# Ids of three banks laid in runs with gaps, Gram units and z's split moved, in a DLRM tower kernel

## The chip, the cores and the metric

One core of one Trainium2 chip runs the kernel. The metric is the device time of one launch in microseconds (us), the median of several runs; lower is better. Engines: TensorE (PE in the profile; PEld its weight loads), VectorE (DVE), ScalarE (ACT), GpSimd (POOL), and SyncE (SP), which here only issues DMAs; SPq, ACTq and POOLq are DMA issues of those engines.

## The reference, cut to what matters

2048 samples have one id each in 27 embedding tables (width 128). Ten tables have 1000 rows, the others 1250, 12500 or 125000. The 27 vectors of a sample are multiplied with each other (351 products of pairs), 16 dense features are appended, and three layers follow.

```
e = jnp.stack([tbl_0[ids[:, 0]], ..., tbl_26[ids[:, 26]]], axis=1)      # 2048 x 27 x 128
xactions = jnp.einsum('bfd,bgd->bfg', e, e)
z = xactions[:, _TRIL_I, _TRIL_J]                                      # 351 pairs
h = jnp.concatenate([z, dense_ctx], axis=1)
h = jnp.maximum(h @ W_top1 + b_top1, 0.0)                              # 367 -> 512
h = jnp.maximum(h @ W_top2 + b_top2, 0.0)                              # 512 -> 256
y = h @ W_top3                                                         # 256 -> 1
```

## The kernel before

The samples are worked in 8 blocks of 256, block 0 to block 7. Tables reach the core's memory in two ways.

**Gathered tables.** 16 tables are gathered from HBM by GpSimd's indirect DMAs, one DMA per table and half block (128 samples), 32 a block (`gather`, L387; in block 0 three more tables, 38 DMAs). They land in `emb`. TensorE transposes four of them at a time (`turn(b, h, g)`, L423, h the half, g the group) into a bank `p_turn`, and ScalarE copies that into `emb_t` (L624). A gather of block b+1 waits until the group that it overwrites was turned for block b, so GpSimd can work up to one block ahead.

**Picked tables.** 11 small tables stay in the core's memory, split into a high and a low part (`parts`, `large_parts`). A row is picked by a matmul with a one-hot: VectorE compares the ids of two tables for 256 samples each (`ids_wide`, uint16, 512 wide) with the row numbers of one chunk of 125 rows (`make`, L789) and writes a one-hot of 512 fp32r values; TensorE multiplies it with that chunk (`pick`, L447, four matmuls a chunk, two where the bank has one table). Six "banks" w = 0..5: banks 0 to 4 hold two tables of 1000 rows (8 chunks), bank 5 one table of 1250 rows (10 chunks, 256 wide). A block has 50 compares. There are four one-hot buffers (`ONEHOTS`), so compare number m waits for chunk m-4 to be used.

**Gram units.** `grams(b, v)` (L462), four a block, each 64 samples: 64 small matmuls (128 records in the trace) that form all pair products; ScalarE copies each unit out (L643), SyncE stores the block's four to HBM (`store_gram`, L312, L313) after the last of them, and reads the pairs back in the layout of layer 1 (`load_z`: `load_pairs`, L253, three chunks c of 4 DMAs, with the dense features). ScalarE makes the high part of z (`high_of_z`), VectorE the low part (`low_of_z`, L806), and TensorE runs `layer1`, `layer2`, `layer3` for block b-1 inside step b.

**Order.** Every engine has its own list of work, written out by hand, and runs it strictly in order, with semaphores between the engines. `first_step` does block 0 and the picks of block 1; `step(b)`, b = 1..6, turns and multiplies block b, picks block b+1 and runs the layers of block b-1; `last_step` has the turns and Gram units of block 7 and the layers of block 6, `last_layers` those of block 7. In the profile step b begins with `turn(b, 0, 0)`: step 1 at 82.73 us, the last step at 340.84 us.

SyncE's list in a step: `load_z(b-1)`, then the ids of block b+2 for banks 0 to 4 (each after its last compare for block b+1), then the store of block b, then the ids of bank 5.

## Time and profile before

| | before |
|---|---|
| median of 3 runs | 398.38 us (396.65 to 399.42) |
| the profiled execution | 395.85 us, span 393.9 us |
| TensorE busy | 335.2 us (85%) |
| GpSimd busy | 277.1 us (70%) |
| VectorE busy | 202.5 us (51%) |
| ScalarE busy | 157.9 us (40%) |
| chain that ended last | POOL 57%, issue 19%, PE 11%, DVE 5%, DMA 5% |

The span is from the first to the last instruction; the execution's own time is 1.95 us longer. "Issue" is time in which an engine waited for nothing that the profile shows. A matmul's end is modelled, so TensorE's busy share is not its share of peak.

### The profile page before, as it was taken

To read this page: it belongs to the slowest core of one execution; us is meant where nothing else is said; L and a number is where in the kernel's file an instruction comes from. 1 tells how busy PE (TensorE), PEld (TensorE's weight loads), DVE (VectorE), ACT (ScalarE), POOL (GpSimd) and SP (SyncE) were. 2 spreads that over 40 slices of the span, in tenths; PEclk is the share of its full clock that TensorE was granted. 3 is DMA by queue.
4 is the path that set the end of the run, shared out by engine and by line. 5 is a ranking of instruction groups with operands and counts; after the bars stand their busy time and mean duration, and the time that the engine had idled before them with its cause. 6 is when DMAs were issued, how large, how long until landed. Compare 5 with 4: busy or idle time off the path is not lost.

```text
span 393.9 us, 14062 instructions
## 1 busy us (share of the span) xinstructions
PE 335.2 (85%) x6290; PEld 316.2 (80%) x6290; DVE 202.5 (51%) x467; ACT 157.9 (40%) x266; POOL 277.1 (70%) x274
## 2 busy tenths in 40 slices
PE   0768887679899999999999999997999999863686
PEld 0758777569799988999898989897999889743676
DVE  3688569447534764477445854475447644200211
ACT  2361444223363445433452345343534355421514
POOL 6887778777777777777777777777777777771200
PEclk9998999859899999999999999999999999975689
DMA  6995344453322533254322642253325311341400
GB/s 165 248 236 123 94 117 144 146 186 93 94 69 69 195 87 102 66 177 99 110 68 91 180 110 57 68 197 99 90 70 180 93 53 55 130 139 31 157 18 1
DMA packets 33925, 44.35 MB, mean 113 GB/s; under 512 B 19051, under 2 KB 25832, under 8 KB 33866
## 3 DMA queue, kind: packets, MB, share of 16 engines
q1 hardware_dynamic: 24834, 26.04, 22.5%
q0 software_dynamic: 8512, 17.31, 16.3%
q8 instruction: 49, 0.80, 0.8%
q10 hardware_dynamic: 520, 0.12, 0.1%
q14 instruction: 10, 0.08, 0.1%
HBM read 32.94 MB, written 10.49 MB: 110 GB/s over the span
## 4 chain that ended last, share of the span: by engine, by line
POOL 57%; issue 19%; PE 11%; DVE 5%; DMA 5%; ACT 2%; ACTq 1%; SPq 1%
POOL emb L387 57%; PE p_pick L447 5%; DMA work<-in_tbl 4%; DVE onehot L789 2%; DVE parts L795 2%; PE p_mlp L468 2%; PE p_gram L462 1%; ACTq L253 1%; PE p_turn L489 1%; PE p_pick L468 1%; DMA emb<-in_tbl,idx 1%; ACT parts L609 1%; PE p_mlp L505 1%; PE p_gram L468 1%; PE p_turn L423 0%
## 5 line engine op out<-in xcount | busy, mean ns | idle before, releaser
L387 POOL DMA_INDIRECT emb<-in_tbl,idx x262 | 273.8, 1045 | 80.7 <-issue 79.0
L789 DVE TENSOR_SCALAR onehot<-ids_wide,row_no 125x512 fp32r<-125x512 uint16 (+1 forms) x382 | 162.8, 478 | 66.8 <-PE p_pick L447 61.1
L447 PE MATMUL p_pick<-onehot,parts 125*128 125x256 f32 x1248 | 165.7, 290 | 28.6 <-DVE parts L795 17.6
L447 PEld LDWEIGHTS p_pick<-onehot,parts 125*128 125x128 f32 x1248 | 155.8, 197 | 31.8 <-issue 17.0
L618 ACT ACTIVATE emb_t<-p_pick 128x512 f32<-128x512 f32 (+1 forms) x46 | 40.1, 873 | 85.6 <-PE p_pick L447 85.6
L462 PE MATMUL p_gram<-emb_t 128*27 128x27 f32 x4096 | 57.4, 198 | 11.0 <-issue 5.3
L462 PEld LDWEIGHTS p_gram<-emb_t 128*27 128x27 f32 x4096 | 47.6, 109 | 22.3 <-issue 13.6
L624 ACT ACTIVATE emb_t<-p_turn 128x512 f32<-128x512 f32 x64 | 46.1, 726 | 40.5 <-PE p_turn L423 40.5
L423 PE MATMUL p_turn<-ident,emb 128*128 128x128 f32 x256 | 40.6, 284 | 6.9 <-DMA emb<-in_tbl,idx 6.4
L643 ACT ACTIVATE work<-p_gram 128x432 f32<-128x432 f32 x32 | 17.0, 532 | 53.8 <-PE p_gram L462 51.1
L812 DVE TENSOR_TENSOR hid_parts<-work,hid_parts 128x256 fp32r<-128x256 f32 x32 | 13.6, 425 | 46.4 <-ACT hid_parts L667 46.4
L423 PEld LDWEIGHTS p_turn<-ident,emb 128*128 128x128 f32 x256 | 30.0, 145 | 8.5 <-DMA emb<-in_tbl,idx 7.2
L468 PE MATMUL p_mlp<-z_parts,w_parts 117*128 117x256 f32 (+2 forms) x252 | 34.8, 294 | 2.2 <-DVE z_parts L806 2.1
L806 DVE TENSOR_TENSOR z_parts<-work,z_parts 117x256 fp32r<-117x256 f32 (+2 forms) x24 | 9.0, 423 | 51.8 <-ACT z_parts L655 51.8
L468 PEld LDWEIGHTS p_mlp<-z_parts,w_parts 117*128 117x128 f32 (+2 forms) x252 | 32.2, 198 | 2.8 <-DVE z_parts L806 2.2
L447 PE MATMUL p_pick<-onehot,large_parts 125*128 125x256 f32 x140 | 21.7, 298 | 4.0 <-DVE onehot L789 2.3
L489 PE MATMUL p_mlp<-hid_parts,w_parts 128*128 128x256 f32 x168 | 21.3, 282 | 1.5 <-DVE hid_parts L812 1.5
L447 PEld LDWEIGHTS p_pick<-onehot,large_parts 125*128 125x128 f32 x140 | 18.1, 191 | 5.2 <-DVE onehot L789 2.7
L489 PEld LDWEIGHTS p_mlp<-hid_parts,w_parts 128*128 128x128 f32 x168 | 20.5, 188 | 1.7 <-DVE hid_parts L812 1.7
L664 ACT ACTIVATE work<-p_mlp,b_sb 128x256 f32<-128x256 f32 x28 | 13.3, 475 | 8.4 <-PE p_mlp L468 7.4
L667 ACT ACTIVATE hid_parts<-work 128x256 fp32r<-128x256 f32 x32 | 13.4, 418 | 1.0
L609 ACT ACTIVATE parts<-work 125x1024 fp32r<-125x1024 f32 x8 | 8.5, 1056 | 12.5 <-DMA work<-in_tbl 12.5
(38 smaller groups left out, 86.9 us busy)
## 6 DMA issues: line engine op xcount, KB each, us to landing
gram_dram<-work SPq DMA_DIRECT2D x8, 864.0 KB
ids_wide<-in_ids_p SPq DMA_DIRECT2D x39, 128.0 KB, 3.3
work<-in_tbl SPq DMA_DIRECT2D x9, 480.0 KB
emb<-in_tbl,idx POOLq DMA_INDIRECT x262, 3.0
gram_dram<-work SPq DMA_DIRECT2D x8, 416.0 KB
work<-gram_dram SPq DMA_DIRECT2D x88, 29.2 KB
emb<-in_tbl SPq DMA_DIRECT2D x2, 480.0 KB
work<-in_w_pairs SPq DMA_DIRECT2D x3, 234.0 KB
```

The source lines that it names most:

```text
L387: pool.indirect_dma_start(emb[:, h, slot], None, tables[f], bass.IndirectOffsetOnAxis(idx[:, b, h, at:at + 1], 0),).then_inc(landed, 16)
L423: last = pe.transpose(p_turn[r % 2][:, k * P:(k + 1) * P], emb[:, h, g * GROUP + k], ident[:])
L447: last = pe.matmul(p_pick[w % 2][:, cols], rows, onehot[:, hot, cols], start=c == 0 and part == 0 and n == tables_of(w)[0], stop=c == CHUN ...
L462: last = pe.matmul(p_gram[v % 2][32 * q:32 * q + F, k * F:(k + 1) * F], e, e, start=True, stop=True)
L468: last = pe.matmul(bank[:, 0:BLOCK], w1_parts[0:ZK[c], wp, c, n * P:(n + 1) * P], z_parts[0:ZK[c], zp, c], start=c == 0 and wp == zp == 0, ...
L489: last = pe.matmul(bank[:, 0:BLOCK], w2_parts[:, wp, n, m * P:(m + 1) * P], hid1_parts[:, hp, n], start=n == 0 and wp == hp == 0, stop=n = ...
L618: act.activation(embeddings(b % 2, NG + n[0], len(n), 0, BLOCK), p_pick[w % 2][:, 0:width(w)].rearrange("p (n s) -> p s n", s=BLOCK), ACT. ...
L624: act.activation(embeddings(b % 2, g * GROUP, GROUP, h * P, P), p_turn[turns_done(b, h, g) % 2][:].rearrange("p (k s) -> p s k", k=GROUP), ...
L643: act.activation(columns, p_gram[v % 2][:, 0:FILL * F].rearrange("p (k f) -> p f k", f=F), ACT.Copy).then_inc(gram_copied, 1)
L667: act.activation(hid1_parts[:, 0, n], hid[:, n % 2], ACT.Copy).then_inc(hid1_high, 1)
L789: dve.tensor_scalar(onehot[:, made % ONEHOTS, 0:width(w)], ids_wide[0:ROWS, w, 0:width(w)], row_no[0:ROWS, number:number + 1], None, ALU.i ...
L812: dve.tensor_tensor(hid1_parts[:, 1, n], hid[:, n % 2], hid1_parts[:, 0, n].bitcast(f32), ALU.subtract).then_inc(hid1_split, 1)
```

## The change

The ids of a bank are laid on the host in `runs` runs of `run` ids with one unused id behind each run. Banks 0 to 2 keep one run of 512. Banks 3 and 4 have three runs of 171 (512 ids and one spare), bank 5 three of 87 (256 and five spare). A compare of banks 3 and 4 reads 3 x 171 ids, the gaps skipped, and writes one run of 513 values; one of bank 5 writes 261. TensorE reads the same 512 or 256 of them as before. A one-hot buffer is 513 values long instead of 512.

In a step, the Gram units move on TensorE and, with them, their copies on ScalarE; the low part of z moves behind the second half of bank 3's compares on VectorE. In the last step ScalarE issues the four pair loads of z's last chunk for block 6, which SyncE issued before.

```
+IDS = [(1, 2 * BLOCK, 0)] * 3 + [(3, 171, 1)] * 2 + [(3, 87, 5)]
+IDS_WIDE = 3 * (171 + 1)
...
-        ids_wide = sb("ids_wide", [P, PBANKS, 2 * BLOCK], u16)
+        ids_wide = sb("ids_wide", [P, PBANKS, IDS_WIDE], u16)
-        onehot = sb("onehot", [ROWS, ONEHOTS, 2 * BLOCK], f32r)
+        onehot = sb("onehot", [ROWS, ONEHOTS, 2 * BLOCK + 1], f32r)
...
             def load_wide(b, w):
-                n = tables_of(w)
-                sp.dma_start(ids_wide[:, w, 0:width(w)],
-                             ids_p[b:b + 1, n[0]:n[-1] + 1].rearrange("o n s -> o (n s)")
-                             .broadcast_to([P, width(w)])).then_inc(wide_in[w], 16)
+                runs, run, _ = IDS[w]
+                n = runs * (run + 1)
+                sp.dma_start(ids_wide[:, w, 0:n], ids_p[b:b + 1, w, 0:n].broadcast_to([P, n]))\
+                    .then_inc(wide_in[w], 16)
...
                 for c in range(ZCHUNKS):
                     if c == 1:
                         sp.wait_ge(wrap_stored, (b + 1) * 16)
-                    load_pairs(sp, b % 2, c, z_in[c])
+                    if not (b == LAST - 1 and c == ZCHUNKS - 1):
+                        load_pairs(sp, b % 2, c, z_in[c])
                     if DROWS[c]:
                         load_dense(b, c)
...
                 turn(b, 1, 0)
-                grams(b, 0)
                 pick(b + 1, 3, early)
                 turn(b, 1, 1)
+                grams(b, 0)
                 pick(b + 1, 3, late)
-                grams(b, 1)
                 layer1(b - 1, range(0, 2))
                 turn(b, 1, 2)
                 layer1(b - 1, range(2, N1))
+                grams(b, 1)
                 pick(b + 1, 4, early)
                 turn(b, 1, 3)
                 pick(b + 1, 4, late)
+                grams(b, 2)
                 layer2(b - 1)
-                grams(b, 2)
+                grams(b, 3)
                 pick(b + 1, 5, ahead)
                 layer3(b - 1)
                 pick(b + 1, 5, rest)
-                grams(b, 3)
...
                 copy_turned(LAST, 1, 0)
+                act.wait_ge(z_split, (LAST - 1) * ZCHUNKS)
+                act.wait_ge(gram_stored, LAST * 16)
+                act.wait_ge(wrap_stored, LAST * 16)
+                load_pairs(act, (LAST - 1) % 2, 2, z_in[2])
                 copy_turned(LAST, 1, 1)
...
-                    dve.tensor_scalar(onehot[:, made % ONEHOTS, 0:width(w)], ids_wide[0:ROWS, w, 0:width(w)],
+                    runs, run, _ = IDS[w]
+                    ids = bass.AP(ids_wide, w * IDS_WIDE, [[PBANKS * IDS_WIDE, ROWS], [run + 1, runs], [1, run]])
+                    dve.tensor_scalar(onehot[:, made % ONEHOTS, 0:runs * run], ids,
                                       row_no[0:ROWS, number:number + 1], None, ALU.is_equal)\
...
-                make(b + 1, 3, early)
+                make(b + 1, 3, all_of[3])
                 low_of_z(b - 1)
-                make(b + 1, 3, late)
                 make(b + 1, 4, early)
...
+    for w, (runs, run, spare) in enumerate(IDS):
+        ids = low[:, PICKED[2 * w:2 * w + 2]].reshape(BLOCKS, BLOCK, -1).transpose(0, 2, 1).reshape(BLOCKS, -1)
+        ids = _np.pad(ids, ((0, 0), (0, spare))).reshape(BLOCKS, runs, run)
+        wide[:, w, 0:runs * (run + 1)] = _np.pad(ids, ((0, 0), (0, 0), (0, 1))).reshape(BLOCKS, -1)
```

The cut pieces are, in order: the constants, the buffers, SyncE's loads, TensorE's `step(b)`, ScalarE's `last_step()`, VectorE's `make` and its `step(b)`, and the layout on the host. ScalarE's `step(b)` moves `copy_gram` in the same way as TensorE's moves `grams`.

**TensorE, the middle of a step**, from `turn(b, 1, 0)` on (p_turn: transposes; p_gram: a Gram unit; p_pick with parts: half of bank 3 or 4; p_mlp with z_parts: half of layer 1). Before:

```order
L423 MATMUL p_turn<-ident,emb 128x128 x4
L462 MATMUL p_gram<-emb_t 27x27 x64
L447 MATMUL p_pick<-onehot,parts 128x256 x16
L423 MATMUL p_turn<-ident,emb 128x128 x4
L447 MATMUL p_pick<-onehot,parts 128x256 x16
L462 MATMUL p_gram<-emb_t 27x27 x64
L468 MATMUL p_mlp<-z_parts,w_parts 128x256 x18
L423 MATMUL p_turn<-ident,emb 128x128 x4
L468 MATMUL p_mlp<-z_parts,w_parts 128x256 x18
```

Here each of the first two Gram units follows a transpose group or bank 3 at once, ahead of layer 1. Now:

```order
L428 MATMUL p_turn<-ident,emb 128x128 x4
L452 MATMUL p_pick<-onehot,parts 128x256 x16
L428 MATMUL p_turn<-ident,emb 128x128 x4
L467 MATMUL p_gram<-emb_t 27x27 x64
L452 MATMUL p_pick<-onehot,parts 128x256 x16
L473 MATMUL p_mlp<-z_parts,w_parts 128x256 x18
L428 MATMUL p_turn<-ident,emb 128x128 x4
L473 MATMUL p_mlp<-z_parts,w_parts 128x256 x18
L467 MATMUL p_gram<-emb_t 27x27 x64
```

The first Gram unit stands behind half of bank 3 and a transpose group, the second behind layer 1.

**TensorE, the end of a step**, from the second half of bank 4 to the first transposes of the next step (p_mlp with hid_parts: layer 2; p_pick with large_parts: half of bank 5). Before:

```order
L447 MATMUL p_pick<-onehot,parts 128x256 x16
L489 MATMUL p_mlp<-hid_parts,w_parts 128x256 x24
L462 MATMUL p_gram<-emb_t 27x27 x64
L447 MATMUL p_pick<-onehot,large_parts 128x256 x10
L505 MATMUL p_mlp<-w_sb,work 128x1 x4
L447 MATMUL p_pick<-onehot,large_parts 128x256 x10
L462 MATMUL p_gram<-emb_t 27x27 x64
L423 MATMUL p_turn<-ident,emb 128x128 x4
```

Here the fourth unit is the last work of the step. Now:

```order
L452 MATMUL p_pick<-onehot,parts 128x256 x16
L467 MATMUL p_gram<-emb_t 27x27 x64
L494 MATMUL p_mlp<-hid_parts,w_parts 128x256 x24
L467 MATMUL p_gram<-emb_t 27x27 x64
L452 MATMUL p_pick<-onehot,large_parts 128x256 x10
L510 MATMUL p_mlp<-w_sb,work 128x1 x4
L452 MATMUL p_pick<-onehot,large_parts 128x256 x10
L428 MATMUL p_turn<-ident,emb 128x128 x4
```

The third unit stands ahead of layer 2, and the fourth behind it and ahead of bank 5, so the block's store can begin before bank 5 is picked.

**VectorE, one step**, from bank 0's compares on (z_parts: the low part of z; hid_parts: that of layer 1's result). Before:

```order
L789 TENSOR_SCALAR onehot<-ids_wide,row_no 125x512 x28
L806 TENSOR_TENSOR z_parts<-work,z_parts 117x256
L806 TENSOR_TENSOR z_parts<-work,z_parts 122x256
L806 TENSOR_TENSOR z_parts<-work,z_parts 128x256
L789 TENSOR_SCALAR onehot<-ids_wide,row_no 125x512 x8
L812 TENSOR_TENSOR hid_parts<-work,hid_parts 128x256 x4
L789 TENSOR_SCALAR onehot<-ids_wide,row_no 125x512 x4
L789 TENSOR_SCALAR onehot<-ids_wide,row_no 125x256 x9
```

The 28 compares are 24 of banks 0 to 2 and the first four of bank 3. Now:

```order
L800 TENSOR_SCALAR onehot<-ids_wide,row_no 125x512 x24
L800 TENSOR_SCALAR onehot<-ids_wide,row_no 125x513 x8
L817 TENSOR_TENSOR z_parts<-work,z_parts 117x256
L817 TENSOR_TENSOR z_parts<-work,z_parts 122x256
L817 TENSOR_TENSOR z_parts<-work,z_parts 128x256
L800 TENSOR_SCALAR onehot<-ids_wide,row_no 125x513 x4
L823 TENSOR_TENSOR hid_parts<-work,hid_parts 128x256 x4
L800 TENSOR_SCALAR onehot<-ids_wide,row_no 125x513 x4
L800 TENSOR_SCALAR onehot<-ids_wide,row_no 125x261 x9
```

All eight compares of bank 3 stand ahead of z's low part, and those of banks 3, 4 and 5 have the new widths.

**ScalarE, the last step's copies** (emb_t from p_turn: copies of transposes; work from p_gram: of Gram units). Before:

```order
L624 ACTIVATE emb_t<-p_turn 128x128x4 x4
L643 ACTIVATE work<-p_gram 128x27x16
L624 ACTIVATE emb_t<-p_turn 128x128x4 x2
L643 ACTIVATE work<-p_gram 128x27x16
L624 ACTIVATE emb_t<-p_turn 128x128x4 x2
L643 ACTIVATE work<-p_gram 128x27x16 x2
```

Here ScalarE only copies. Now:

```order
L629 ACTIVATE emb_t<-p_turn 128x128x4 x4
L648 ACTIVATE work<-p_gram 128x27x16
L629 ACTIVATE emb_t<-p_turn 128x128x4
L257 DMA work<-gram_dram 117x1x64 x4
L629 ACTIVATE emb_t<-p_turn 128x128x4
L648 ACTIVATE work<-p_gram 128x27x16
L629 ACTIVATE emb_t<-p_turn 128x128x4 x2
L648 ACTIVATE work<-p_gram 128x27x16 x2
```

Four DMA issues stand between the copies of `turn(7, 1, 0)` and `turn(7, 1, 1)`.

## Rows read from the trace of the kernel before

**Rows 1.** Stretches: us; busy us and count per engine; TensorE clock; DMA share; GB/s
```profile
82.73:340.84 258.11, 246.37 (x4758) 234.45 (x4753) 145.17 (x349) 109.13 (x187) 198.94 (x195) 0.98 0.36 106
340.84:365.16 24.32, 13.43 (x544) 10.65 (x544) 0.00 (x0) 7.35 (x12) 11.66 (x13) 0.68 0.35 108
```

**Rows 2.** Groups by shape: shapes, count; busy us, mean ns; idle before, releaser
```profile
L387 POOL DMA_INDIRECT emb<-in_tbl,idx x262 | 273.8, 1045 | 80.7 <-issue 79.0 <-DMA idx<-in_ids_g 1.1 <-PE p_turn L423 0.6
...
L789 DVE TENSOR_SCALAR onehot<-ids_wide,row_no 125x512 fp32r<-125x512 uint16 x312 | 139.8, 500 | 33.8 <-PE p_pick L447 29.3 <-DMA ids_wide<-in_ids_p 3.7 <-issue 0.5
...
L789 DVE TENSOR_SCALAR onehot<-ids_wide,row_no 125x256 fp32r<-125x256 uint16 x70 | 23.8, 379 | 33.0 <-PE p_pick L447 31.8
...
L806 DVE TENSOR_TENSOR z_parts<-work,z_parts 117x256 fp32r<-117x256 f32 x8 | 3.4, 424 | 50.0 <-ACT z_parts L655 50.0
...
L800 DVE TENSOR_TENSOR w_parts<-work,w_parts 117x512 fp32r<-117x512 f32 x1 | 0.7, 691 | 0.1
```

**Rows 3.** Waits: engine, line, waited for: us in total, times, longest
```profile
PE p_turn L423 <- DMA emb<-in_tbl,idx: 6.4, 3, 3.4
```

**Rows 4.** One stretch of POOL's gathers alone: us, busy us, count, clock, DMA
```profile
102.76:315.05 212.29, 163.49 (x161) 0.99 0.37 107
```

**Rows 5.** Timeline, one step: start us, us, engine, line, count, idle before
```profile
179.90 5.40 DVE L789 TENSOR_SCALAR onehot<-ids_wide,row_no 125x512 fp32r<-125x512 uint16 x12 [0.40 <-PE p_pick L447]
...
180.62 1.25 POOL L387 DMA_INDIRECT emb<-in_tbl,idx  x1 [0.31 <-issue]
...
184.83 0.95 POOL L387 DMA_INDIRECT emb<-in_tbl,idx  x1 [0.30 <-issue]
186.08 0.95 POOL L387 DMA_INDIRECT emb<-in_tbl,idx  x1 [0.31 <-issue]
...
189.76 1.10 DVE L806 TENSOR_TENSOR z_parts<-work,z_parts 117x256 fp32r<-117x256 f32 x3 [4.46 <-ACT z_parts L655]
```

**Rows 6.** Timeline of the last step and the tail
```profile
355.21 0.94 POOL L387 DMA_INDIRECT emb<-in_tbl,idx  x1 [0.30 <-issue]
...
357.79 1.12 PE L423 MATMUL p_turn<-ident,emb 128*128 128x128 f32 x4 [3.44 <-DMA emb<-in_tbl,idx]
...
359.71 1.80 PE L462 MATMUL p_gram<-emb_t 128*27 128x27 f32 x135 [0.80 <-ACT emb_t L624]
363.53 1.63 PE L462 MATMUL p_gram<-emb_t 128*27 128x27 f32 x121 [2.02 <-issue]
...
373.77 3.89 ACTq L253 DMA_DIRECT2D work<-gram_dram  x4
```

**Rows 7.** Timeline: Gram units, z loads and waits for one-hots
```profile
94.65 3.25 SPq L253 DMA_DIRECT2D work<-gram_dram  x4
...
100.57 1.83 PE L462 MATMUL p_gram<-emb_t 128*27 128x27 f32 x128
...
149.30 2.15 PE L447 MATMUL p_pick<-onehot,parts 125*128 125x256 f32 x16 [0.46 <-DVE onehot L789]
...
225.97 3.26 SPq L253 DMA_DIRECT2D work<-gram_dram  x4
...
276.09 2.11 PE L447 MATMUL p_pick<-onehot,parts 125*128 125x256 f32 x16 [1.95 <-DVE onehot L789]
...
318.23 2.15 PE L447 MATMUL p_pick<-onehot,parts 125*128 125x256 f32 x16 [0.59 <-DVE onehot L789]
```

**Rows 8.** Gram units (b, 0) of steps 2 to 6, their sum alone
```profile
sum 14.83, PE 11.60; mean PE 2.32
```

**Rows 9.** Gram units (b, 1) of steps 2 to 6, their sum alone
```profile
sum 8.00, PE 7.54; mean PE 1.51
```

**Rows 10.** Timeline of the first step, VectorE and TensorE
```profile
32.15 1.76 DVE L789 TENSOR_SCALAR onehot<-ids_wide,row_no 125x512 fp32r<-125x512 uint16 x4
...
60.42 3.27 DVE L789 TENSOR_SCALAR onehot<-ids_wide,row_no 125x512 fp32r<-125x512 uint16 x8
61.05 4.01 PE L447 MATMUL p_pick<-onehot,parts 125*128 125x256 f32 x32 [2.52 <-DVE onehot L789]
...
66.14 4.01 PE L447 MATMUL p_pick<-onehot,parts 125*128 125x256 f32 x32 [0.64 <-ACT emb_t L618]
...
73.68 0.80 PE L447 MATMUL p_pick<-onehot,large_parts 125*128 125x256 f32 x2 [2.29 <-DVE onehot L789]
```

More of the change, by code:

```diff
@@ L891 @@
     low = _np.ascontiguousarray(given["ids"]).view(_np.uint16).reshape(SAMPLES, F, 2)[:, :, 0]
+    wide = _np.zeros((BLOCKS, PBANKS, IDS_WIDE), _np.uint16)
+    for w, (runs, run, spare) in enumerate(IDS):
+        ids = low[:, PICKED[2 * w:2 * w + 2]].reshape(BLOCKS, BLOCK, -1).transpose(0, 2, 1).reshape(BLOCKS, -1)
+        ids = _np.pad(ids, ((0, 0), (0, spare))).reshape(BLOCKS, runs, run)
+        wide[:, w, 0:runs * (run + 1)] = _np.pad(ids, ((0, 0), (0, 0), (0, 1))).reshape(BLOCKS, -1)
     laid = {
         "ids_g": given["ids"][:, GATHERED + EXTRA].reshape(BLOCKS, HALVES, P, NG + len(EXTRA)).transpose(2, 0, 1, 3),
-        "ids_p": low[:, PICKED].reshape(BLOCKS, BLOCK, NP).transpose(0, 2, 1),
+        "ids_p": wide,
         "dense_t": given["dense_ctx"].reshape(BLOCKS, HALVES, QUADS, HSPAN, DENSE)
```

8 lines of the change are left out of this document (4 added, 4 removed).

## Prediction

> **What bounds the kernel now.** I read the stretches first. From step 1 to the last step (82.73 to 340.84 us) TensorE is busy 246.4 of 258.1 us, at a clock share of 0.98, so most of its idle time has little left to give. In the last step it is busy 13.4 of 24.3 us only [rows 1]. The waits say why: TensorE waited for gathered rows only three times, 6.4 us in all [rows 3], and the longest of the three, 3.44 us, stands in front of the last transposes, behind the last gather, which started at 355.21 us [rows 6]. The groups then show GpSimd: 262 gathers of 1045 ns, and 79.0 us of "issue" between them, which is 0.30 us each; it waited for TensorE 0.6 us in the whole run [rows 2]. So GpSimd runs freely from start to end, about as fast as TensorE, and the end of its list sets the end of the kernel; TensorE is the near second. From the end of the last gather (356.15) to the end of the span (393.9) there are 37.7 us: landing, transposes, two Gram units, the layers.
>
> **What slows a gather.** The timeline of one step has the answer. While VectorE compares without a break (12 compares from 179.90 on), a gather takes 1.25 us; while it is idle (4.46 us before 189.76), gathers take 0.95 us [rows 5]. Free of disturbance a gather costs 0.95 + 0.30 = 1.25 us of GpSimd's time. In the steady part 160 of them take 212.29 us [rows 4], 1.327 each, so 12.3 us are lost in five blocks, 2.46 us a block. The Trainium skill has a rule for this ("SBUF — State Buffer", section "Who interferes with whom"): a VectorE operation in a two-port mode and GpSimd shut each other out of a shared port pair for a whole instruction. By that rule, the trace agrees (0.95 against 1.25 us).
>
> **Is the new compare out of that mode?** A compare of 512 takes 500 ns and one of 256 takes 379 ns; a subtraction with two inputs takes 424 ns for 256 and 691 ns for 512 columns [rows 2]. The second pair gives (691 - 424) / 256 = 1.04 ns a column; the first gives half or less, 0.47 ns. So the compare now handles two elements at a time. The new one reads three rows and writes one; the trace has no such form. Its bounds: unchanged at 0.50 us if the engine still takes two at a time, and twice that, 1.00 us, if nothing of the fixed part stays. I take one element at a time with today's fixed part: 0.50 + 256 x 0.00104 = 0.77 us, since the slope of the subtractions is the nearest row; bank 5's goes from 0.38 to 0.51. The pitch of eight compares in a row goes from 3.27 / 8 = 0.41 [rows 10] to 0.68 us. The skill ("Vector Engine (DVE) Microarchitecture Reference", section 5.1) lets a two-port mode run where the outermost counts of source and destination are even, or odd and equal; 3 against 513 is neither. By that rule, the mode is left, which gives the same 0.77 us.
>
> **The sum, GpSimd's side.** A step has 24 compares of banks 0 to 2 (12.0 us), 16 of banks 3 and 4 (8.0) and 10 of bank 5 (3.8). Banks 3 to 5 are 11.8 of 23.8 us, so I give them half of the loss, 1.22 us a block. There are 190 compares of these banks, 26 a block, so 7.3 blocks' worth: 8.9 us. Below stands 0 (the mode is kept); above, their share of all that gathers take over 0.95 us: 273.8 - 262 x 0.95 = 24.9 us, times 86.5 / 163.6 of the compare time, 13.2 us. The last gather then ends at 356.15 - 8.9 = 347.3, and the last Gram unit at 356.3 instead of 365.16.
>
> **The sum, TensorE's side.** It must be ready for that.
> - First step: four slower compares of block 0's bank 3 stand on the chain (32.15, 1.76 us), 4 x 0.27 = 1.1 us. TensorE then waits for the compares of bank 3 of block 1 (2.52 us at 61.05) and uses a chunk in 4.01 / 8 = 0.50 us [rows 10]. VectorE makes one in 0.68, so 8 x 0.18 = 1.4 us are lost, and the same again in bank 4 (66.14). Bank 5's wait (73.68) moves along. About 4.0 us late at step 1.
> - Steps 1 to 6: four one-hots can be ready ahead, and the new order puts a Gram unit (1.5 us) between the halves of bank 3 and another one ahead of bank 4, so I cost the slower compares at nothing. Without these units as cover four compares would lose 4 x 0.18 = 0.7 us a bank. Bank 5 has layer 3 as cover, and 0.4 us of slack.
> - Today's wait of the second half of bank 3 goes, since z's low part no longer stands ahead of its compares: five such waits from 149.30 (0.46) to 318.23 (0.59), with 1.95 at 276.09 among them [rows 7], some 3.6 us together. Layer 1 waits for z's low part next, and has it: the fourth Gram unit is done about 4 us earlier in a step, with it the store and the z loads.
> - The Gram unit (b, 0) takes 14.83 us in five steps, (b, 1) only 8.00 [rows 8, 9]. The slow ones run while SyncE issues z's pair loads (225.97 to 229.23 in step 4); in step 1, where the loads were issued by 97.9, the unit at 100.57 took 1.83 us [rows 7]. In the new order the loads are issued 4 us earlier and the unit comes 2.4 us later, so they no longer meet: 6.8 us.
> - Together TensorE begins the last step at 340.84 + 4.0 - 3.6 - 6.8 = 334.4.
> - In it ScalarE's four new DMA issues cost 3.9 us, by the four at 373.77 [rows 6], and the copy of `turn(7, 1, 1)` and all behind it are queued there. From the step's start, if no gather were late: four groups and copies 3.6, first unit 1.8 + 1.4 (it now meets z's loads), copies 1.2, issues 3.9, copy 0.7, group 0.6, three copies 1.9, two units 3.5, and the 2.0 of issue between them that stands in the trace too [rows 6]: 20.6 us, against 24.3 today [rows 1]. So 355.0, 1.3 us ahead of GpSimd's 356.3.
>
> GpSimd still ends last: span 393.9 - 8.9 = 385.0, the profiled execution's own time 395.85 - 8.9 = 387.0. The median of the runs stands 2.5 us above that execution, so **389.5 us**.
>
> **Rivals.**
> - *TensorE becomes the bound (0.20).* The Gram units (b, 0) stay slow, as if their place in the instruction stream and not the loads made them so. For it: they are slow in all of steps 2 to 6. Against: the fast one at 100.57. Then the last step begins at 341.2, its units end at 361.8, a gain of 3.4 us: 395.0 us.
> - *The compare doesn't leave its mode (0.12).* Then gathers stay at 1.327 us, the end of GpSimd's list stays, and what TensorE gains is waited away in front of the last transposes: 398 us. For it: the trace has no compare with rows of odd count.
> - *Slower (0.08).* The compare costs its upper bound, pitch 0.91. Each of the terms of the first step doubles, 8 us late at step 1; in each step the cover of half a bank is missing, some 1.3 us, 8 us in six. With the 3.6 us of saved waits the last step begins at 353, its units end at 374: 8.5 us slower, 407 us. It decides from 4.8 us net lateness on (340.84 + 4.8 + 20.6 is today's 365.2 plus 1), since GpSimd's gain is then worth nothing. Against: the 1.04 ns a column of the subtractions. The skill (same page, section 5.2) has a related price: pairs that start on an odd word cost 1.30 instead of 1.054 ns a column, and two of the four one-hot buffers now start on an odd word. By it a compare would cost 0.1 us more, which no run here shows.
>
> **How the numbers follow.** Forecast 0.58, rivals 0.20, 0.12, 0.08, and 0.02 for anything else. A difference of 1% is about what a measurement of this kernel can tell from none, that is 394.4 and 402.4 us. The forecast's own range is 385.2 (13.2 us) to 393; half of the first rival lies under 394.4. So faster 0.68, same 0.24, slower 0.08. The range runs from 385.2 to 396.5, which leaves out the second and third rival.
>
> **What would show it.** Gathers during the compares of banks 3 to 5 at 0.95 us, and during those of banks 0 to 2 still up to 1.25; the last gather ending near 347; compares of 513 near 0.77 us and of 261 near 0.51; step 1 about 4 us later than 82.73, the last step near 334; Gram units (b, 0) near 1.6 us; no wait for one-hots in bank 3; the wait ahead of the last transposes still for the gathered rows. I am wrong if the gathers don't change, if TensorE waits for one-hots in every step, or if the last Gram units wait for ScalarE's copy behind its DMA issues.

## The result, and the profile after

| | before | after |
|---|---|---|
| median | 398.64 us (396.65 to 399.42, 4 runs) | 392.88 us (391.93 to 394.02, 4 runs) |
| ratio | | 0.9899 [0.9856, 0.9942] |
| span of the profiled execution | 393.9 us | 390.3 us |
| step 1 begins | 82.73 | 86.96 |
| last step begins | 340.84 | 341.47 |
| last gather ends | 356.15 | 353.40 |

The kernel became 1.0% faster, where 2.2% (8.9 us) was forecast. (By the quotient of the two medians alone, 0.9856, it is 1.4%, the lower end of the ratio's interval; the table's ratio, 0.9899, is used throughout.) The last gather was to end 8.9 us sooner and ended 2.75 us sooner; the last step was to begin at 334.4 and began at 341.47.

The page after, busy times and the chain that ended last; before, POOL had 57% of the chain:

```profile
PE 339.9 (87%) x6290; PEld 321.4 (82%) x6290; DVE 238.3 (61%) x467; ACT 156.6 (40%) x266; POOL 272.1 (70%) x274
...
PE 76%; DVE 8%; issue 5%; DMA 4%; ACT 3%; POOL 2%; SPq 1%; ACTq 0%
```

The stretches from step 1 to the last step and the last step [rows 1] (columns: stretch, its length, then busy us of PE, PEld, DVE, ACT, POOL, TensorE's clock, DMA share, GB/s):

```profile
86.96:341.47 254.51, 247.83 (x4760) 237.32 (x4753) 174.13 (x349) 107.81 (x187) 195.70 (x194) 0.99 0.39 110
341.47:365.00 23.53, 14.91 (x554) 12.20 (x553) 1.10 (x3) 8.58 (x16) 9.20 (x10) 0.85 0.37 118
```

The six steps take 254.5 us (258.1 before), and TensorE is busy 247.8 of them (246.4 of 258.1 before): it works more in fewer microseconds. The groups by shape [rows 2]:

```profile
L392 POOL DMA_INDIRECT emb<-in_tbl,idx x262 | 268.8, 1026 | 82.9 <-issue 78.6 <-PE p_turn L428 3.3 <-DMA idx<-in_ids_g 1.0
...
L800 DVE TENSOR_SCALAR onehot<-ids_wide,row_no 125x512 fp32r<-125x512 uint16 x192 | 89.8, 515 | 22.5 <-PE p_pick L452 18.9 <-DMA ids_wide<-in_ids_p 3.6
L800 DVE TENSOR_SCALAR onehot<-ids_wide,row_no 125x513 fp32r<-125x513 uint16 x120 | 80.9, 739 | 11.1 <-PE p_pick L452 10.5
...
L800 DVE TENSOR_SCALAR onehot<-ids_wide,row_no 125x261 fp32r<-125x261 uint16 x70 | 29.3, 478 | 43.0 <-PE p_pick L452 42.4
```

A compare of 513 takes 739 ns, one of 261 takes 478. The gathers take 5.0 us less than before, but GpSimd idles 2.2 us more (80.7 before). The waits say for what, and that TensorE hardly waits for gathered rows any more [rows 3]:

```profile
PE p_pick L452 <- DVE onehot L800: 7.7, 5, 2.8
...
POOL emb L392 <- PE p_turn L428: 3.3, 3, 2.7
...
PE p_turn L428 <- DMA emb<-in_tbl,idx: 1.4, 1, 1.4
```

The timeline: banks 3 and 4 of block 1 in the first step [rows 10], z's subtractions in step 2, gathers under compares of 512 (183.67 on) and of 513 (from about 188 on) [rows 5], the last step [rows 6]:

```profile
62.38 5.32 DVE L800 TENSOR_SCALAR onehot<-ids_wide,row_no 125x513 fp32r<-125x513 uint16 x8
...
63.26 5.77 PE L452 MATMUL p_pick<-onehot,parts 125*128 125x256 f32 x32 [2.76 <-DVE onehot L800]
69.70 5.23 PE L452 MATMUL p_pick<-onehot,parts 125*128 125x256 f32 x32 [0.24 <-DVE onehot L800]
...
151.48 1.09 DVE L817 TENSOR_TENSOR z_parts<-work,z_parts 117x256 fp32r<-117x256 f32 x3
151.56 1.82 POOL L392 DMA_INDIRECT emb<-in_tbl,idx  x1 [0.30 <-issue]
...
183.67 9.15 DVE L800 TENSOR_SCALAR onehot<-ids_wide,row_no 125x512 fp32r<-125x512 uint16 x16 [0.49 <-PE p_pick L452]
...
185.27 1.15 POOL L392 DMA_INDIRECT emb<-in_tbl,idx  x1 [0.30 <-issue]
...
189.43 0.94 POOL L392 DMA_INDIRECT emb<-in_tbl,idx  x1 [0.30 <-issue]
...
349.81 1.38 ACTq L257 DMA_DIRECT2D work<-gram_dram  x1
...
351.22 2.48 ACTq L257 DMA_DIRECT2D work<-gram_dram  x3
...
352.46 0.94 POOL L392 DMA_INDIRECT emb<-in_tbl,idx  x1 [0.30 <-issue]
...
354.97 0.66 PE L428 MATMUL p_turn<-ident,emb 128*128 128x128 f32 x4 [1.35 <-DMA emb<-in_tbl,idx]
...
359.94 1.21 PE L467 MATMUL p_gram<-emb_t 128*27 128x27 f32 x121 [2.13 <-issue]
```

Banks 3 and 4 of the first step take TensorE 5.77 and 5.23 us (4.01 each before). Gathers beside compares of 513 take 0.94 us. But three subtractions in a row stretch one gather to 1.82 us; in steps 2 to 6 one gather each is hit, with 1.82, 1.46, 1.81, 1.47 and 1.81 us, together 3.7 us over 0.94. The kernel before has the same three in a row, and the ten gathers that meet them there lose 0.7 us in all. The longest of them, beside the subtractions at 189.76 that [rows 5] show:

```profile
189.84 1.18 POOL L387 DMA_INDIRECT emb<-in_tbl,idx  x1 [0.30 <-issue]
```

So most of these 3.7 us are new. The last transposes wait 1.35 us for their rows and 3.44 before: TensorE and GpSimd now reach the end of the last step nearly together.

Stretches of TensorE alone: the Gram units (b, 0) and (b, 1) of steps 2 to 6 as sums [rows 8, 9], and bank 2's 32 matmuls of step 3, from the first one's start to the last one's start (the count takes in neighbours):

```profile
sum 9.29, PE 8.60; mean PE 1.72
...
sum 8.75, PE 8.19; mean PE 1.64
...
184.83:188.54 3.71, 3.71 (x34) 1.00 0.29 71
```

The units (b, 0) fell from 14.83 to 9.29 us, but (b, 1) grew from 8.00 to 8.75. All 24 units of the six steps together, before and after, each from its first matmul's start to its last one's:

```profile
sum 42.49, PE 37.77; mean PE 1.57
```
```profile
sum 40.74, PE 36.95; mean PE 1.54
```

All told they gained 1.75 us: the units (b, 3) alone grew by 2.1 us. The row of bank 2 above is new: the kernel before does the same 31 distances in 3.51 us (below).

### The profile page after: what moved, and what is told of

Read it like the earlier page. It is cut to its first block, busy times and chain, and to the rows that moved or that the text cites. A ratio compares the mean times of both kernels' runs of the same rounds, so it can differ in the third digit from the quotient of the medians.

```text
span 390.3 us, 14063 instructions
## 1 busy us (share of the span) xinstructions
PE 339.9 (87%) x6290; PEld 321.4 (82%) x6290; DVE 238.3 (61%) x467; ACT 156.6 (40%) x266; POOL 272.1 (70%) x274
## 4 chain that ended last, share of the span: by engine, by line
PE 76%; DVE 8%; issue 5%; DMA 4%; ACT 3%; POOL 2%; SPq 1%; ACTq 0%
PE p_pick L452 40%; PE p_gram L467 12%; PE p_mlp L473 8%; PE p_turn L428 6%; PE p_mlp L494 6%; DVE onehot L800 5%; DMA work<-in_tbl 4%; DVE parts L806 2%; PE p_mlp L510 2%; POOL emb L392 2%; PE p_turn L494 1%; PE p_pick L473 1%; DVE w_parts L811 1%; DMA emb<-in_tbl,idx 1%; ACT emb_t L623 1%
## 5 line engine op out<-in xcount | busy, mean ns | idle before, releaser
L392 POOL DMA_INDIRECT emb<-in_tbl,idx x262 | 268.8, 1026 | 82.9 <-issue 78.6
L800 DVE TENSOR_SCALAR onehot<-ids_wide,row_no 125x512 fp32r<-125x512 uint16 (+2 forms) x382 | 198.9, 579 | 76.6 <-PE p_pick L452 71.7
L452 PE MATMUL p_pick<-onehot,parts 125*128 125x256 f32 x1248 | 172.9, 296 | 24.7 <-DVE parts L806 19.3
L452 PEld LDWEIGHTS p_pick<-onehot,parts 125*128 125x128 f32 x1248 | 161.0, 199 | 27.6 <-issue 17.5
L467 PE MATMUL p_gram<-emb_t 128*27 128x27 f32 x4096 | 56.0, 194 | 11.3 <-issue 4.9
L467 PEld LDWEIGHTS p_gram<-emb_t 128*27 128x27 f32 x4096 | 45.9, 104 | 22.7 <-issue 13.4
L428 PE MATMUL p_turn<-ident,emb 128*128 128x128 f32 x256 | 39.6, 280 | 1.8 <-DMA emb<-in_tbl,idx 1.4
L473 PEld LDWEIGHTS p_mlp<-z_parts,w_parts 117*128 117x128 f32 (+2 forms) x252 | 33.1, 203 | 2.2 <-DVE z_parts L817 2.2
L494 PE MATMUL p_mlp<-hid_parts,w_parts 128*128 128x256 f32 x168 | 22.3, 286 | 2.4 <-DVE hid_parts L823 1.5
L494 PEld LDWEIGHTS p_mlp<-hid_parts,w_parts 128*128 128x128 f32 x168 | 20.6, 188 | 3.0 <-DVE hid_parts L823 1.7
```

The lines of the kernel that those rows point to most:

```text
L392: pool.indirect_dma_start(emb[:, h, slot], None, tables[f], bass.IndirectOffsetOnAxis(idx[:, b, h, at:at + 1], 0),).then_inc(landed, 16)
L428: last = pe.transpose(p_turn[r % 2][:, k * P:(k + 1) * P], emb[:, h, g * GROUP + k], ident[:])
L452: last = pe.matmul(p_pick[w % 2][:, cols], rows, onehot[:, hot, cols], start=c == 0 and part == 0 and n == tables_of(w)[0], stop=c == CHUN ...
L467: last = pe.matmul(p_gram[v % 2][32 * q:32 * q + F, k * F:(k + 1) * F], e, e, start=True, stop=True)
L473: last = pe.matmul(bank[:, 0:BLOCK], w1_parts[0:ZK[c], wp, c, n * P:(n + 1) * P], z_parts[0:ZK[c], zp, c], start=c == 0 and wp == zp == 0, ...
L494: last = pe.matmul(bank[:, 0:BLOCK], w2_parts[:, wp, n, m * P:(m + 1) * P], hid1_parts[:, hp, n], start=n == 0 and wp == hp == 0, stop=n = ...
```

## The experiments

All times are medians; the ratio is to the kernel before, run on the same chip beside it. The runs stood on four chips, so compare them by their ratios and not by their times: e1 to e4 on one, e5 to e8 on another, e9 to e11 on a third, e12 to e14 on a fourth. The last four columns are read from each run's one profiled execution.

| run | us | ratio [95%] | step 1 | last step | six steps | gathers end |
|---|---|---|---|---|---|---|
| e1_slots513 | 397.28 | 1.0014 [0.9977, 1.0051] | 84.62 | 344.80 | 260.2 | 357.8 |
| e2_aligned | 392.57 | 0.9848 [0.9760, 0.9935] | 89.06 | 343.51 | 254.4 | 348.7 |
| e3_two_port | 395.45 | 0.9961 [0.9917, 1.0004] | 84.75 | 336.55 | 251.8 | 356.9 |
| e4_compares_only | 402.82 | 1.0166 [1.0094, 1.0239] | 87.66 | 353.09 | 265.4 | 351.8 |
| e5_order_only | 394.17 | 0.9935 [0.9901, 0.9970] | 83.65 | 330.66 | 247.0 | 355.1 |
| e6_pitch576 | 395.83 | 0.9953 [0.9920, 0.9987] | 82.39 | 339.31 | 256.9 | 357.0 |
| e7_two_blocks_plain | 389.24 | 0.9801 [0.9772, 0.9829] | 83.66 | 336.31 | 252.7 | 348.3 |
| e8_low_z_spread | 393.33 | 0.9880 [0.9842, 0.9917] | 90.05 | 345.01 | 255.0 | 350.8 |
| e9_plain_576 | 390.75 | 0.9856 [0.9820, 0.9892] | 86.11 | 338.83 | 252.7 | 348.9 |
| e10_plain_576_spread | 390.97 | 0.9849 [0.9816, 0.9882] | 85.11 | 337.50 | 252.4 | 352.9 |
| e11_after_576 | 394.26 | 0.9925 [0.9876, 0.9975] | 90.44 | 344.15 | 253.7 | 354.2 |
| e12_base_kept | 391.16 | 0.9893 [0.9849, 0.9937] | 83.15 | 331.76 | 248.6 | 351.3 |
| e13_wider_ids | 396.83 | 0.9998 [0.9968, 1.0029] | 83.92 | 340.76 | 256.8 | 357.1 |
| e14_base_kept_spread | 388.51 | 0.9805 [0.9768, 0.9841] | 84.72 | 333.98 | 249.3 | 350.7 |

### The two halves of the change, each alone

**e5_order_only**: the kernel before with the new order on TensorE, ScalarE, VectorE and SyncE (the pieces of the diff from `load_z` to `last_step()`, and VectorE's `step(b)`), and nothing of the ids.

> The kernel before with only the new order (Gram units, z's low parts after the whole of bank 3, the last block's third pair load from ScalarE's queue); one-hot buffers of 512 values, ids in one run, every compare two-port. Theory (the order is worth what was forecast on TensorE, 2.1 us a step, and of what came back 0.7 us is its own, in layer 2, bank 4 and the Gram units; the other 0.5 to 0.9 is that of the buffers and the one-port compares): steps 2 to 6 at 40.5 us with banks 0 to 2 back at 11.3 us together (11.8 after), the first step as before (step 1 at 83 us), step 7 starting near 336 us, and then gathers that still end at 356 us, since they lose what they lost before, so that GpSimd sets the end and the kernel takes 394 to 396 us. Rival (the order brings the give-back of the picks too): banks 0 to 2 at 11.8 us, steps at 41.2 us, step 7 at 340. Rival of the forecast's own terms (GpSimd alone bounds, the order gains nothing): the time of before, 398.

Its groups:

```profile
L388 POOL DMA_INDIRECT emb<-in_tbl,idx x262 | 272.8, 1041 | 80.7 <-issue 78.3
```

Its stretch from step 1 to the last step, and its waits:

```profile
83.65:330.66 247.01, 241.24 (x4759) 0.99 0.40 111
```
```profile
PE p_turn L424 <- DMA emb<-in_tbl,idx: 15.6, 7, 3.9
```

The order alone takes 11.1 us out of the six steps (258.1 to 247.0), and GpSimd, whose gathers are as slow as before, takes it back: TensorE waits 15.6 us for rows (6.4 before). The last step begins even sooner than expected (330.7, not 336), and the gain that is left is 0.65%. That is little: e6 below, which only sets the one-hot buffers further apart and leaves the matmuls at their pace, came out at 0.9953.

**e4_compares_only**: the kernel before with the ids in runs, and buffers 528 and 544 apart.

```
+IDS = [(1, 2 * BLOCK, 0)] * 3 + [(3, 171, 1)] * 2 + [(3, 87, 5)]
-        ids_wide = sb("ids_wide", [P, PBANKS, 2 * BLOCK], u16)
+        ids_wide = sb("ids_wide", [P, PBANKS, 544], u16)
-        onehot = sb("onehot", [ROWS, ONEHOTS, 2 * BLOCK], f32r)
+        onehot = sb("onehot", [ROWS, ONEHOTS, 528], f32r)
```

> The compares of the change with the order of the kernel before, aligned buffers. If the compares alone carry the gain: gathers during banks 3 to 5 at 0.95 us, last gather near 350, 389 to 393. If the order carries it: z's low part and the Gram unit under the loads cost TensorE as before (7 and 3.6 us) and four slower compares wait behind z's low part, so steps of 42.5 us or more, the last step begins at 345 or later, 396 to 402.

Its groups:

```profile
L392 POOL DMA_INDIRECT emb<-in_tbl,idx x262 | 265.0, 1012 | 85.1 <-issue 77.8 <-PE p_turn L428 6.1 <-DMA idx<-in_ids_g 1.2
L452 PE MATMUL p_pick<-onehot,parts 125*128 125x256 f32 x1248 | 176.2, 296 | 30.4 <-DVE parts L802 19.2 <-DVE onehot L796 10.7 <-issue 0.6
...
L796 DVE TENSOR_SCALAR onehot<-ids_wide,row_no 125x513 fp32r<-125x513 uint16 x120 | 80.5, 739 | 0.9 <-PE p_pick L452 0.8
```

The compares alone are worth 8.8 us of gather time, and cost TensorE more: its six steps take 265.4 us, and the kernel is 1.7% slower. VectorE idled only 0.9 us ahead of the compares of 513 (11.1 in the changed kernel): it has no slack in banks 3 and 4 without the new order. The compares need the order. Whether they add anything to it in the changed kernel isn't shown by its time: 0.9899 and e5's 0.9935 have intervals that overlap. It is shown for e7 below (0.9801).

**e3_two_port**: the changed kernel with the ids of all banks in one run.

```
-IDS = [(1, 2 * BLOCK, 0)] * 3 + [(3, 171, 1)] * 2 + [(3, 87, 5)]
+IDS = [(1, 2 * BLOCK, 0)] * 5 + [(1, BLOCK, 0)]
```

> The changed kernel with the ids of banks 3 to 5 in one run again, so that source and destination counts are equal; order, buffers of 513 and all else kept. If the one-port compares bring GpSimd's gain: compares back to 0.50 and 0.38 us, gathers during banks 3 to 5 up to 1.25 us again, a block of 32 gathers 43.5 us instead of 42.3, last gather near 360, 6 us slower than the changed kernel (399). If they bring nothing in the steady part (a block took 42.4 us before the change and 42.3 after it): blocks stay at 42.3, step 1 begins at 82.7 instead of 87.0, and the kernel is at 391 to 395.

```profile
L392 POOL DMA_INDIRECT emb<-in_tbl,idx x262 | 274.6, 1048 | 80.7 <-issue 78.0 <-PE p_turn L428 1.5 <-DMA idx<-in_ids_g 1.1
```

```profile
84.75:336.55 251.80, 245.93 (x4760) 0.99 0.41 109
```

These are its group of gathers and its six steps. Order and buffers are those of the changed kernel, and the gathers are back at 1048 ns: the form of the compare is what quickens them. Over all runs, the six executions with two-port compares alone have gathers of 272.8 to 275.4 us, the five with the new compares in every block 262.6 to 269.6. The kernel was less slow than expected (395.45 us, not 399; last gather at 356.9, not 360). The six steps take 251.8 us against 254.5, so the one-port compares cost TensorE 2.7 us there. And they take 4.8 us more than e5's 247.0, busy time 4.7 us more (245.93 and 241.24), with the same order and the same compares. What differs is where the buffers stand (and one id more in each load of ids). The picks of banks 0 to 4, counted from each matmul's start to the next one's without the waits, take 121.9 us here and 117.3 in e5, which is nearly all of it.

### Where a one-hot buffer stands

**e1_slots513**: the kernel before, `onehot` 513 values a buffer and not 512.

> The kernel before with one-hot buffers of 513 instead of 512 values and nothing else: only addresses change. Theory A (addresses): TensorE's pick matmuls cost more when the buffers leave their old grid; half a bank's chunk goes from 0.453 us to about 0.475 in bank 2, the mean of the pick matmuls from 290 to about 295 ns, a step from 41.9 to 42.8 us, the last step begins 6 to 8 us later than 340.8, and the kernel is 1 to 4 us slower (part of it hides in the last step's wait for gathers). Theory B (VectorE's longer, one-port compares slow the reads of TensorE): nothing changes, 290 ns, 398.4 us.

Only half of this came: the matmuls did slow down, the last step began 4.0 us later and not 6 to 8, and the time didn't move (1.0014).

**e2_aligned**: the changed kernel, `onehot` 528 and `ids_wide` 544 a buffer.

> The changed kernel with one-hot buffers 528 values apart and id rows 544 apart, so that every buffer starts at the same place of a 64-byte grid as in the kernel before. Theory A: pick matmuls back to 290 ns, steps of about 40.3 instead of 41.5 us, the last step begins near 335 instead of 341.5; GpSimd's last gather (353.4) then is the bound and the kernel gains only 1 to 3 us more, 390 to 392. Theory B: as the changed kernel, 296 ns, 392.9 us.

This missed: the last step began at 343.5, not near 335, and the matmuls below came back half way only.

**e6_pitch576**: the kernel before, `onehot` 576 a buffer.

> The kernel before with one-hot buffers 576 values apart (512 used), nothing else. It asks what of a buffer's address stretches the matmuls of a pick: a chunk of four matmuls took 453 ns with buffers 512 apart, 469 to 493 with 513, 465 to 471 with 528. Theory (the start of a buffer inside a larger block of addresses counts, 256 values or more): 576 apart gives 453 for buffers whose start is a multiple of that block and more for others, so a pattern over the four buffers. Rival (any start that is a multiple of 64 values is as good): 453 for all four. Rival (anything but 512 apart is worse): 465 or more for all. Time within 0.5% of before in each case, since GpSimd sets the end.

**e11_after_576**: the changed kernel, `onehot` 576 a buffer.

> The changed kernel with one line changed: one-hot buffers 576 values apart and not 513. Theory (a start that is a multiple of 64 values costs a matmul nothing, as 576 apart showed in the kernel before: 453 ns for four in all four buffers): the chunks of bank 2 at 453 ns in every buffer (469 to 493 as changed), banks 0 to 2 back from 11.8 to 11.3 us a step, steps 2 to 6 from 41.5 to 40.8 us, step 7 3 us sooner if the first step stays; the gathers, whose compares are unchanged, end at 352 to 353 us, so that they set the end again and the kernel takes 390 to 392 us. Rival (the 513 written values, of which the last lies beside the 512 that a matmul reads, cost it and not the start): chunks at 465 ns or more still, steps at 41.5 us, 392.9 us as changed.

**e13_wider_ids**: the kernel before, with only

```
-        ids_wide = sb("ids_wide", [P, PBANKS, 2 * BLOCK], u16)
+        ids_wide = sb("ids_wide", [P, PBANKS, 2 * BLOCK + 4], u16)
```

> The kernel before with ids buffers 516 values apart and not 512, nothing else: the same compares, the same values, the same order, and the one-hot buffers 512 apart from a start moved by those 48 bytes. Theory (the place alone stretches the matmuls of the picks, whatever the compares write): bank 2's four matmuls at 480 ns and not 453, banks 0 to 2 at 11.8 us a step and not 11.4, and the time within 0.5% of before, as GpSimd sets the end. Rival (the 513 values or the one-port compares stretch them): 453 ns.

Bank 2's matmuls in step 3, from the first start to the last, as stretches of TensorE, for the kernel before, then e1, e2, e6, e11 and e13:

```profile
180.99:184.50 3.51, 3.51 (x33) 1.00 0.38 94
```
```profile
181.96:185.69 3.73, 3.73 (x34) 1.00 0.30 74
```
```profile
186.99:190.61 3.62, 3.62 (x34) 1.00 0.36 89
```
```profile
180.49:184.00 3.51, 3.51 (x33) 1.00 0.35 83
```
```profile
187.71:191.42 3.71, 3.71 (x33) 1.00 0.34 86
```
```profile
180.67:184.38 3.71, 3.71 (x33) 1.00 0.31 72
```

The clock is full in all of them, and the instructions are the same. e6 seemed to settle it (a start at a multiple of 64 values costs nothing), and e11 refuted that: 576 apart, and 3.71 us. e13 separates the causes: the compares, the values written and the distance of the buffers are those of before, all four buffers moved together by the 48 bytes that the ids grew by (with all tensors declared behind the ids; the tables that the one-hots are multiplied with didn't move), and the matmuls take 3.71, in every step from 1 to 6. So a move alone stretches them, by 6%. Banks 0 to 2 cost TensorE 11.3 us a step before and 11.8 in e13. It doesn't show in e13's six steps (256.8 us, 258.1 before) nor in its time: the picks take 2.2 us more, but TensorE waits 1.6 us less for one-hots, and GpSimd sets the end.

The place is not the whole cause. In e9 (below) the same four buffers, which don't move within a run, give both paces; this is its bank 2 in step 1 and in step 3:

```profile
98.95:102.46 3.51, 3.51 (x33) 1.00 0.37 86
```
```profile
183.08:186.73 3.65, 3.65 (x34) 1.00 0.36 88
```

e10 does the same. What changes between the steps stays open.

### The first step

**e7_two_blocks_plain**: e2 with the ids of blocks 0 and 1 in one run.

```
-                    runs, run, _ = IDS[w]
+                    runs, run, _ = IDS[w] if b > 1 else (1, width(w), 0)
...
+        wide[0:2, w, 0:runs * run] = ids[0:2].reshape(2, -1)
```

> The changed kernel with one-hot buffers 528 apart and ids 544 apart, and the ids of blocks 0 and 1 in one run, so that the first step's compares, which GpSimd and TensorE wait for, are all two-port and the compares of blocks 2 to 7 are as changed. Theory (the first step's 4 us are the price of the one-port compares while VectorE is the engine waited for there): step 1 starts at 84.5 to 85.5 us and not at 87 to 89, the gathers' last block starts 2 to 3 us sooner, the steps stay at 41.4 us, step 7 starts near 339 and the kernel takes 388.5 us, 0.975 of before and 1% less than changed. Rival (the first step waits for the splits of the pieces and weights, not for the compares): step 1 at 88 to 89 us and 392.5 us as with the aligned buffers alone. Rival (GpSimd takes the place: with the start sooner the gathers lose more in their second half of block 0): step 1 at 85, yet step 7 at 341.

Its timeline:

```profile
67.49 3.98 PE L453 MATMUL p_pick<-onehot,parts 125*128 125x256 f32 x32
...
83.66 0.55 PE L429 MATMUL p_turn<-ident,emb 128*128 128x128 f32 x3
```

Bank 4 of block 1 takes 3.98 us again (5.23 in the changed kernel) and step 1 begins at 83.66. One execution's first step varies by 1.5 us and more, but the two kinds don't overlap: 82.4 to 86.1 in the eleven executions whose first compares are two-port, 87.0 to 90.4 in the five where they are not. 389.24 us is 2.0% under before, and its interval is clear of the changed kernel's. Against e2, with the same buffers, step 1 begins 5.4 us sooner and the span is 4.7 us shorter (390.3 and 385.6), but this execution is the fastest of e7's six, and the ratios of the two runs (0.9848 and 0.9801) have intervals that overlap.

### Three subtractions in a row, and the buffers put back

**e8_low_z_spread**: the changed kernel with z's three subtractions one by one between compares.

```
-                make(b + 1, 3, all_of[3])
-                low_of_z(b - 1)
-                make(b + 1, 4, early)
+                make(b + 1, 3, range(6))
+                for c in range(ZCHUNKS):
+                    low_of_z(b - 1, range(c, c + 1))
+                    make(b + 1, 3 if c < 2 else 4, range(6 + c, 7 + c) if c < 2 else range(1))
+                make(b + 1, 4, range(1, SMALL // 2))
```

> The changed kernel with the three subtractions of z's low part laid between compares of banks 3 and 4, one after each, and not in a row. Theory (three in a row stretch one gather from 0.95 to 1.5 to 1.8 us, 0.7 us a step; one alone costs a gather 0.3 at most or nothing): no gather over 1.4 us in these places, the gathers 0.5 us a block shorter and the last of them ending 2 to 3 us sooner than in the changed kernel (353.4), and the kernel 0 to 1.5 us faster than changed, since TensorE and ScalarE end the last step with it. Rival (each subtraction costs its gather 0.25 to 0.6 us wherever it stands): the same sum spread over three gathers, their end at 353 and 392.5 to 393 us. Rival (layer 1 of TensorE waits for the later z): steps 0.5 to 1 us longer and the kernel slower than changed by up to 4 us.

Its timeline in step 2, and its group of gathers:

```profile
152.18 0.41 DVE L817 TENSOR_TENSOR z_parts<-work,z_parts 117x256 fp32r<-117x256 f32 x1
152.33 1.08 POOL L392 DMA_INDIRECT emb<-in_tbl,idx  x1 [0.30 <-issue]
...
153.17 0.41 DVE L817 TENSOR_TENSOR z_parts<-work,z_parts 122x256 fp32r<-122x256 f32 x1
...
153.72 0.94 POOL L392 DMA_INDIRECT emb<-in_tbl,idx  x1 [0.30 <-issue]
```
```profile
L392 POOL DMA_INDIRECT emb<-in_tbl,idx x262 | 263.5, 1006 | 85.6 <-issue 78.3
```

A gather that meets one subtraction takes 0.94 to 1.08 us; what all such gathers lose falls from 3.7 to 0.5 us. The gathers take 5.3 us less than in the changed kernel and end at 350.8. The kernel is no faster for it, since TensorE began the last step at 345.0.

The 5.3 us aren't the worth of spreading. e2 has the three subtractions in a row like the changed kernel, and its gathers take less still; this is its group, and a gather beside the subtractions of step 3:

```profile
L393 POOL DMA_INDIRECT emb<-in_tbl,idx x262 | 262.6, 1002 | 84.4 <-issue 78.3 <-PE p_turn L429 4.9 <-DMA idx<-in_ids_g 1.1
```
```profile
194.81 0.94 POOL L393 DMA_INDIRECT emb<-in_tbl,idx  x1 [0.30 <-issue]
194.91 1.08 DVE L818 TENSOR_TENSOR z_parts<-work,z_parts 117x256 fp32r<-117x256 f32 x3
```

Here the gather starts 0.10 us ahead of the subtractions and takes 0.94 us; in the changed kernel one that started 0.08 us behind them took 1.82. In all of e2 the gathers that meet them lose nothing. So the same three cost 3.7 us of gather time in one execution and nothing in another. When a gather happens to start counts, but not alone: the one of 1.18 us in the kernel before also started 0.08 us behind them.

**e12_base_kept** is e7 with `onehot` and `ids_wide` 576 a buffer, so that the first one-hot buffer stands 768 bytes above its place in the kernel before. **e14_base_kept_spread** is that with e8's edit.

> The version with the ids of blocks 0 and 1 in one run and one-hot buffers 576 values apart, its ids buffers now 576 apart too, so that the first one-hot buffer stands 768 bytes (3 x 256) above its place in the kernel before; in the runs so far four matmuls of bank 2 took 453 ns where it stood in its old place with 512 or 576 values a buffer, 480 where it had moved by the 48 bytes of the wider ids, 468 where it had moved by 384. Theory (the buffers' place within a block of 256 bytes or less counts, against other buffers that stay put): 453 ns, banks 0 to 2 at 11.3 us a step, steps 2 to 6 at 40.8, 387.5 to 389 us. Rival (any move of the buffer costs it, or what is written into them): 465 or more, steps at 41.2, 389.2 to 390.7 us.

> As the one whose first one-hot buffer stands 768 bytes up, with z's three subtractions laid between compares of banks 3 and 4. Theory (three subtractions in a row cost a gather 0.5 to 0.9 us in a step, one alone 0.05; GpSimd sets the end once TensorE's steps are 40.8 us): 1 to 2 us less than without it, 386 to 388 us. Rival (TensorE ends the last step in both): the same time within 0.5 us.

Bank 2 in step 3 of e12, and the waits of e12 and of e14:

```profile
177.70:181.21 3.51, 3.51 (x34) 1.00 0.28 68
```
```profile
PE p_turn L429 <- DMA emb<-in_tbl,idx: 10.2, 4, 3.9
```
```profile
PE p_turn L429 <- DMA emb<-in_tbl,idx: 6.4, 3, 4.3
```

The matmuls are back at 3.51 and the six steps at 248.6 us (252.7 in e9, which differs in the ids' distance alone; the picks of banks 0 to 4 are 1.8 of these 4.1 us). TensorE then waits 10.2 us for gathered rows: GpSimd bounds again, and e12 is no faster than e9, against what was expected. e14 takes 388.51 us against 391.16, and their intervals don't overlap, so its edit gains. But the profiled executions don't show how: the gathers take 268.9 us in e12 and 268.4 in e14, and those that meet a subtraction lose 1.0 and 0.6 us, not the 3.7 of the changed kernel. The cause of e14's gain stays open. In both, the first gathers (two-port compares in blocks 0 and 1) are slower again, and their list ends at 351 and not 348 as in e7; three other runs with that edit ended at 348.3, 348.9 and 352.9, so a difference of 3 us there lies within what single executions show.

**e9_plain_576** is e7 with `onehot` 576 a buffer, ids still 544; **e10_plain_576_spread** is e9 with e8's edit.

> The version with the ids of blocks 0 and 1 in one run (389.2 us, 0.980 of before), its one-hot buffers 576 values apart and not 528. Theory (the address costs 0.5 us a step on TensorE): steps 2 to 6 at 40.6 to 40.9 us (41.3 before this), step 7 starting at 334 us; gathers in the same 41.3 to 41.8 us a block, the last ending at 348; GpSimd sets the last step's end again, so that half of TensorE's 2.5 us is lost: 388.0 us, 0.977 of before. Rival (TensorE's side sets the end alone): 387 us. Rival (GpSimd sets it already): 389.2 us, no change.

> The same again with z's three subtractions laid between compares of banks 3 and 4 (in the changed kernel that made the last gather end 2.7 us sooner and moved the time by nothing, since TensorE bound there). Theory (here GpSimd sets the end, so its gain counts): gathers end at 346 us and the kernel takes 386.5 to 387.5 us, 0.974 of before. Rival (TensorE's layer 1 is then what is late, or TensorE bounds here too): the time of the version without it, within 0.5 us, with the gathers' end 1.5 to 2.5 us sooner.

Both came out at or slightly above e7 (390.75 and 390.97 us; 0.9856 and 0.9849 of before, e7 0.9801): from step 2 on their bank 2 still takes 0.47 us for four matmuls, and in e10 the gathers ended later than in e9, not sooner. Both missed what was expected of them.

e7 and e14 (0.980 of before) beat both kernels; nothing here tells them apart.

## Why the prediction was right or wrong

**What held.** The compare left its two-port mode: 739 and 478 ns against forecast 770 and 510. The rule of the Trainium skill that was named ("Vector Engine (DVE) Microarchitecture Reference", section 5.1: three rows against 513 columns) gave the same, and the trace agrees. That two of the four buffers start on an odd word costs a compare nothing here: 739 ns in the changed kernel, 739 in e4, where none does. The 1.30 ns that the prediction took from the Trainium skill (same page, section 5.2) is measured with both sources on odd words, while here the destination is. Gathers under the new compares take 0.94 us, those under banks 0 to 2 still up to 1.28. Step 1 was to be 4.0 us late and was 4.2; over all runs the two kinds of first step lie 4.8 us apart on average. ScalarE's four issues were to cost 3.9 us and cost 1.38 + 2.48. The last step, from its start to its last unit, was to take 20.6 us and took 19.7 (341.47 to 361.15).

**The order's sum held, seen alone, but by luck.** 3.6 us of waits and 6.8 us of Gram units make 10.4, and e5 shows 11.1. The wait for one-hots in bank 3 is gone, and of the units (b, 0) 5.5 us came. But the forecast priced only (b, 0) of the four, and took the others to stay as they were; these took longer together, and all four gained 3.2 us in e5 and 1.75 in the changed kernel, not 6.8. Gains that nobody had priced filled the sum in e5: 2.2 us in the transposes and some 2 in the picks (start to start, as above).

**What failed on TensorE: "I cost the slower compares at nothing", and a term that wasn't there.** Net of the first step, the six steps gained 3.6 us (258.1 to 254.5) and not 10.4. The missing part against e5 is 7.5 us: 2.7 us are the one-port compares (e3 against the changed kernel; e12 against e5 gives 1.6), and 4.8 us come with the moved buffers (e3 against e5; e13 shows that a move alone stretches the picks), which the forecast took as a matter of layout without a price. Each is the difference of two single executions. The term of 6.8 us for the Gram units was too large as well: 1.75 us came. So the last step began 7.1 us late.

**What failed on GpSimd: that all other losses would stay as they are.** I gave banks 3 to 5's compares half of the loss by their share of compare time, 8.9 us. That term itself held. Counted gather by gather over 0.94 us (a gather that meets two kinds is shared by overlap), those under banks 3 to 5 lost about 8.4 us before and 0.3 after. But other losses grew in the same execution: by 3.0 us under z's three subtractions (0.7 to 3.7), by 1.1 under banks 0 to 2 and 0.8 under the split of layer 1's result, against 1.6 less in the start-up, where tables and weights are split. So the gathers became 5.0 us shorter. The subtractions' part is not a fixed price: in e2, with the same order and compares, it is nothing, and the gathers became 11.2 us shorter. And 2.2 us came back as idle time: GpSimd waited 2.7 us for `turn(0, 1, 0)`, which the slower first step delays. The forecast made TensorE late by 4 us there and didn't ask who waits for it. So the list ended 2.75 us sooner. Of "GpSimd ends last" only half is left: the chain is TensorE's at 76%, and the last transposes still wait 1.35 us for rows.

**The rivals.** "TensorE becomes the bound" gave the last step at 341.2 and 395.0 us; it came at 341.47 and 392.9 us, but not by its mechanism, since the Gram units (b, 0) did speed up; the time was lost in the picks and in the other units. "The compare doesn't leave its mode" is out; e3 shows what it would have given, 0.996. "Slower" is out with the new order as cover; without that cover (e4) it is what happens, 1.017.
